# Graph attention: loads over 128 partitions, one block of turns on TensorE, the bias on VectorE, reciprocals on GpSimd

## What was changed

Source rows and logs are loaded into 128 partitions instead of 125 (the last tile of logs still into 125). The first four tiles of logs are loaded in `gat_inputs`, once the expert rows have been gathered. Each head's source rows have a semaphore of their own. The bias of the values is added by VectorE as it takes them out of PSUM, in place of a matmul with ones on TensorE and a copy on ScalarE; the bias is loaded broadcast over 125 partitions. GpSimd makes the reciprocals. TensorE turns all columns of a turn in one block, and then mixes in one block. In the self-attention, the ten semaphores of the turned and copied groups become three.

```diff
@@ attention
-        turned_ok = [b.sem(ctx, f"turned_ok{g}") for g in range(GROUPED)]
-        copied = [b.sem(ctx, f"copied{g}") for g in range(GROUPED)]
+        turned_ok = b.sem(ctx, "turned_ok")
+        copied_a = b.sem(ctx, "copied_by_scalar")
+        copied_v = b.sem(ctx, "copied_by_vector")
...
-                        for g in range(GROUPED):
-                            pe.wait_ge(copied[g], m + 1)
+                        pe.wait_ge(*copied(m, 3))
+                        pe.wait_ge(*copied(m, 4))
@@ gat_inputs
-                sp.dma_start(keep.w_b[:], a["L1_gnn_Wb"].rearrange("(a h) e -> a (h e)", a=1)).then_inc(w_in, 16)
+                sp.dma_start(keep.w_b[:].rearrange("p h e -> p (h e)"),
+                             a["L1_gnn_Wb"].rearrange("(a h) e -> a (h e)", a=1).to_broadcast([P, D])).then_inc(w_in, 16)
 
                 for q, (t0, n) in enumerate(QUADS):
                     sp.wait_ge(got_in[q], 16 * n)
+                for n in range(AHEAD):
+                    load_logs(keep, sp, n)
...
+def load_logs(keep, sp, n):
+
+    t = n % T
+    rows = 128 if t < T - 1 else P
+    sp.dma_start(keep.logs[0:rows, n % AHEAD], keep.log_rows[P * t:P * t + rows, :]).then_inc(keep.logs_in[n % AHEAD], 16)
@@ gat: sync engine
-                            sp.dma_start(src[:, i % 2, h, k], rows[row:row + 1, :].to_broadcast([P, NODES])).then_inc(src_in[i % 2], 16)
+                            sp.dma_start(src[:, i % 2, h, k], rows[row:row + 1, :].to_broadcast([128, NODES])).then_inc(src_in[i % 2][h], 16)
...
                         sp.wait_ge(least_ok, 2 * (n - AHEAD) + 2)
-                    sp.dma_start(logs[:, n % AHEAD], keep.log_rows[P * t:P * t + P, :]).then_inc(logs_in[n % AHEAD], 16)
+                        load_logs(keep, sp, n)
@@ gat: TensorE
-                pe.matmul(product[0:P, 128 * x:128 * x + 128], keep.ones[0:1, 0:P], keep.w_b[0:1, 128 * i:128 * i + 128],
-                          start=True, stop=False)
...
                     if s < N + 2:
                         turn_head(s - 2, 0)
-                    if 3 <= s < N + 3:
-                        mix(s - 3, 0, 5)
+                        turn_head(s - 2, 1)
+                        turn_tail(s - 2)
                     if s >= 4:
                         turn_back(s - 4)
-                    if s < N + 2:
-                        turn_head(s - 2, 1)
                     if 3 <= s < N + 3:
-                        mix(s - 3, 5, T)
-                    if s < N + 2:
-                        turn_tail(s - 2)
+                        mix(s - 3, 0, T)
                     if s - 2 + T < N:
                         products(s - 2 + T)
@@ gat: GpSimd
+                for n in range(N):
+                    k = (2 * n) % KEPT
+                    pool.wait_ge(weight_ok, 2 * n + 2)
+                    if n >= 4:
+
+                        pool.wait_ge(added, n - 3)
+                    pool.tensor_scalar(some[:, n % 4], total[:, k:k + 2], 1e-30, None, ALU.max).then_inc(some_ok, 1)
+                    pool.wait_ge(some_ok, n + 1)
+                    pool.tensor_tensor(share[:, n % 4], some[:, n % 4], minus_one[:], ALU.pow).then_inc(share_ok, 1)
@@ gat: VectorE (values was ScalarE's, as a copy, ahead of its first turn and after turns 3, 7 and 9)
+                def values(i, g):
+
+                    t0, w = QUADS[g]
+                    v.wait_ge(product_ok, 3 * i + g + 1)
+                    if g == 0 and i >= 2:
+                        v.wait_ge(mixed_ok, T * (i - 1))
+                    bias = keep.w_b[:, 2 * i:2 * i + 2].rearrange("p h e -> p (h e)").unsqueeze(1).to_broadcast([P, w, 128])
+                    v.tensor_tensor(w_now[:, i % 2, t0:t0 + w], product[0:P, 0:128 * w].rearrange("p (t e) -> p t e", t=w), bias,
+                                    ALU.add).then_inc(w_now_ok, 1)
...
-                    v.tensor_scalar(share[:, n % 2], total[:, k:k + 2], 1e-30, None, ALU.max).then_inc(share_ok, 1)
-                    v.wait_ge(share_ok, 2 * n + 1)
-                    v.reciprocal(share[:, n % 2], share[:, n % 2]).then_inc(share_ok, 1)
-                    v.wait_ge(share_ok, 2 * n + 2)
+                    v.wait_ge(share_ok, n + 1)
...
+                    if s == 0:
+                        for g in range(3):
+                            values(0, g)
+                    if 2 <= s:
+                        i, t = divmod(s - 2, T)
+                        if i + 1 < PAIRS and t in (3, 7, 9):
+                            values(i + 1, t // 4)
```

More of the change, by code:

```diff
@@ L34 @@
 NEVER = 1e30
+AHEAD = 4
 SLOT = 128
@@ L678, in kept_at, with copied @@
             return probs_t[:, m % 2, s0:s0 + 4, g % 2]
+        def copied(m, g):
+            if g in (2, 3):
+                return copied_v, 2 * m + g - 1
+            return copied_a, 3 * m + (1, 2, None, None, 3)[g]
         def turned_at(m, g):
@@ L756, in turn @@
                     if g >= 2:
-                        pe.wait_ge(copied[g - 2], m + 1)
+                        pe.wait_ge(*copied(m, g - 2))
                     elif m > 0:
-                        pe.wait_ge(copied[g + 3], m)
+                        pe.wait_ge(*copied(m - 1, g + 3))
                     elif g == 0:
@@ L764, in turn @@
                         ins = pe.transpose(to[:, P * x:P * x + P], probs[:, m % 2, h, P * s:P * s + P], keep.ident[0:P, 0:P])
-                    ins.then_inc(turned_ok[g], 1)
+                    ins.then_inc(turned_ok, 1)
                 def mix(m, s0, s1):
@@ L834, in copy @@
                         act.wait_ge(mixed_ok, m - 1)
-                    act.wait_ge(turned_ok[g], m + 1)
-                    act.activation(kept_at(m, g), turned_at(m, g).rearrange("p (s d) -> p s d", s=4), ACT.Copy).then_inc(copied[g], 1)
+                    act.wait_ge(turned_ok, GROUPED * m + g + 1)
+                    act.activation(kept_at(m, g), turned_at(m, g).rearrange("p (s d) -> p s d", s=4), ACT.Copy).then_inc(copied_a, 1)
                 def exp(n, h):
@@ L889, in copy @@
                         v.wait_ge(mixed_ok, m - 1)
-                    v.wait_ge(turned_ok[g], m + 1)
-                    v.tensor_copy(kept_at(m, g), turned_at(m, g).rearrange("p (s d) -> p s d", s=4)).then_inc(copied[g], 1)
+                    v.wait_ge(turned_ok, GROUPED * m + g + 1)
+                    v.tensor_copy(kept_at(m, g), turned_at(m, g).rearrange("p (s d) -> p s d", s=4)).then_inc(copied_v, 1)
                 def mixed_copy(m):
@@ L1543, in gat @@
     DEPTH = 3
-    AHEAD = 4
     KEPT = 16
@@ L1547, in gat @@
         own = keep.own
-        src = b.sb(ctx, "src_halves", [P, 2, 2, 2, NODES])
-        logs = b.sb(ctx, "logs", [P, AHEAD, NODES])
+        src = b.sb(ctx, "src_halves", [128, 2, 2, 2, NODES])
+        logs, logs_in = keep.logs, keep.logs_in
         units = keep.units
@@ L1554, in gat @@
         total = b.sb(ctx, "gat_total", [P, KEPT])
-        share = b.sb(ctx, "gat_share", [P, 2, 2])
+        share = b.sb(ctx, "gat_share", [P, 4, 2])
+        some = b.sb(ctx, "gat_some", [P, 4, 2])
+        minus_one = b.sb(ctx, "minus_one", [P, 2])
+        some_ok = b.sem(ctx, "some_ok")
+        minus_ok = b.sem(ctx, "minus_ok")
         mean_t = b.sb(ctx, "gat_mean_t", [128, 2, P])
@@ L1560, in gat @@
         product = b.ps(ctx, "gat_product", [128, 512])
-        src_in = [b.sem(ctx, f"src_in{u}") for u in range(2)]
-        logs_in = [b.sem(ctx, f"logs_in{u}") for u in range(AHEAD)]
+        src_in = [[b.sem(ctx, f"src_in{u}{h}") for h in range(2)] for u in range(2)]
         leaky_ok = b.sem(ctx, "leaky_ok")
@@ L1610, in weight @@
                     k = (2 * n + h) % KEPT
+                    if h == 0 and n >= 8:
+                        act.wait_ge(share_ok, n - 7)
                     act.wait_ge(least_ok, 2 * n + h + 1)
@@ L1627, in copy_head @@
                                    heads[0:P, h, :, 0:4 * P].rearrange("p a (s d) -> p a s d", s=4), ACT.Copy).then_inc(head_copied[h], 1)
[L1629 to L1636, removed]
                 def copy_mean(n):
@@ L1642, in copy_mean @@
                     act.activation(mean_t[:, n % 2], mixed[:, n % 2, 0:P], ACT.Copy).then_inc(mean_t_ok, 1)
-                for g in range(3):
-                    values(0, g)
                 for s in range(1, N + 4):
@@ L1657, in _ @@
                         copy_tail(s - 2)
-                        i, t = divmod(s - 2, T)
-                        if i + 1 < PAIRS and t in (3, 7, 9):
-                            values(i + 1, t // 4)
             @block.tensor
@@ L1713, in products @@
                                         keep.w_s[:, c, 2 * i:2 * i + 2].rearrange("p h e -> p (h e)"),
-                                        start=False, stop=(c == C - 1))
+                                        start=(c == 0), stop=(c == C - 1))
                     if x == 3 or t == T - 1:
@@ L1722, in _ @@
                         turn_head(s - 2, 0)
-                    if 3 <= s < N + 3:
-                        mix(s - 3, 0, 5)
```

(36 more changed lines are left out.)

## The program it belongs to

```python
def _L1_gnn_ref(x, edge_index, Ws, Wb, a_w, a_b):      # 1250 nodes, 20000 edges, 8 heads of 64
    v_src, v_tgt = (edge_index[0], edge_index[1])
    for h in range(Ws.shape[0]):
        Wx = x @ Ws[h] + Wb[h]
        s = Wx[v_tgt] @ a_w[h, :d] + Wx[v_src] @ a_w[h, d:] + a_b[h]
        s = jax.nn.leaky_relu(s, negative_slope=0.2)
        alpha = _segment_softmax(s, v_tgt, n)
        outs.append(jax.ops.segment_sum(alpha[:, None] * Wx[v_src], v_tgt, num_segments=n))
    return jnp.stack(outs, axis=1).reshape(n, -1)
```

## The kernel as it stood

| what | value |
|---|---|
| time, median of three | 1915.87 us |
| profiled execution: its time, its span | 1916.15 us, 1914.4 us |
| TensorE busy | 1672.2 us, 87% |
| VectorE busy | 918.8 us, 48% |
| ScalarE busy | 603.2 us, 32% |
| VectorE, `leaky` (L1746): busy, idle just before | 117.9 us, 24.8 us |
| VectorE, `shifted` (L1753): busy, idle just before | 113.5 us, 27.5 us |
| TensorE, `mix` (L1695): busy, idle just before | 104.8 us, 30.0 us |
| mean granted TensorE clock | 0.936 |

### One profiled run, no edit

One profiled execution on the slowest core, in us unless ns is written; L12 is line 12 of the kernel. 1 busy time (PEld: TensorE's weight loads), 2 busy tenths in 40 slices (PEclk: granted clock), 3 DMA queues, 4 the chain that ended last, 5 costly groups with the idle time before them and its releaser, 6 DMA issues. The chain is left out here.

```text
span 1914.4 us, 27122 instructions
## 1 busy us (share of the span) xinstructions
PE 1672.2 (87%) x9341; PEld 1060.6 (55%) x9342; DVE 918.8 (48%) x1850; ACT 603.2 (32%) x1126; POOL 80.8 (4%) x102
## 2 busy tenths in 40 slices
PE   0897999799999999793999999999953869999788
PEld 0565444447676767561444444444422758888645
DVE  3999536625464646372111111111106468999651
ACT  0222321115453545310201101011101357788631
POOL 0000001000000000222000000000020000000020
PEclk9998999899999999885999999999985589999978
DMA  6000120100000000314543247330031333332010
GB/s 198 6 2 17 74 111 1 37 13 1 12 1 12 2 1 1 139 78 156 205 192 115 108 160 274 154 115 11 17 69 29 115 131 136 132 131 104 11 50 4
DMA packets 80339, 149.60 MB, mean 78 GB/s; under 512 B 28481, under 2 KB 36825, under 8 KB 76153
## 3 DMA queue, kind: packets, MB, share of 16 engines
q1 hardware_dynamic: 70729, 134.04, 19.3%
q10 hardware_dynamic: 5040, 9.18, 1.4%
q0 software_dynamic: 4480, 5.14, 1.2%
HBM read 127.45 MB, written 20.87 MB: 77 GB/s over the span
## 5 line engine op out<-in xcount | busy, mean ns | idle before, releaser
L1271 PE MATMUL up<-w,y 128*128 x544 | 239.8, 599 | 6.1 <-issue 4.5
L1294 PE MATMUL down<-w,o 128*128 x544 | 238.1, 596 | 3.2 <-ACT o L1332 3.2
L1332 ACT ACTIVATE o<-hid_turned,b_now 128x128 f32<-128x128 f32 x272 | 72.2, 416 | 414.3 <-PE hid_turned L1281 414.2
L1271 PEld LDWEIGHTS up<-w,y 128*128 128x128 f32 x544 | 102.7, 191 | 133.3 <-issue 133.3
L1294 PEld LDWEIGHTS down<-w,o 128*128 128x128 f32 x544 | 102.6, 191 | 126.5 <-issue 126.5
L303 PE MATMUL sums<-hot_src,hot_dst 128*125 128x512 bf16 (+1 forms) x600 | 113.5, 345 | 53.0 <-DVE hot_src L286 53.0
L1370 DVE COPY y<-up 128x512 f32<-128x512 f32 x68 | 47.1, 692 | 223.6 <-PE up L1271 223.6
L877 DVE TENSOR_SCALAR_CACHE_REDUCE probs<-scores 125x1250 f32<-125x1250 f32 x80 | 113.6, 1457 | 73.8 <-PE scores L746 73.8
L1695 PE MATMUL gat_mixed<-y,w_now 125*64 125x125 f32 x1600 | 104.8, 277 | 30.0 <-DVE res L1767 29.1
L1746 DVE SCALAR_TENSOR_TENSOR units<-src_halves,own_halves 125x1250 f32<-125x1250 f32 x80 | 117.9, 1516 | 24.8 <-DMA src_halves<-fifths_rows 23.3
L1753 DVE CUSTOM_DVE_ANT_0 units<-units,logs 125x1250 f32<-125x1250 f32 x80 | 113.5, 1457 | 27.5 <-DMA logs<-log_rows 27.5
(11 more groups left out here) (292 smaller groups left out, 2207.5 us busy)
## 6 DMA issues: line engine op xcount, KB each, us to landing
w<-in_L_ffn_W SPq DMA_DIRECT2D x16, 4096.0 KB, 15.0
logs<-log_rows SPq DMA_DIRECT2D x40, 610.4 KB
log_rows<-log_part SPq DMA_DIRECT2D x10, 610.4 KB
src_halves<-halves_rows SPq DMA_DIRECT2D x8, 610.4 KB
src_halves<-fifths_rows SPq DMA_DIRECT2D x8, 610.4 KB
slots_in<-zeros SPq DMA_DIRECT2D x1, 4608.0 KB, 26.4
y<-slots_in ACTq DMA_DIRECT2D x18, 256.0 KB, 2.8
slots_out<-y ACTq DMA_DIRECT2D x17, 256.0 KB, 2.1
```

The lines of the kernel that those rows point to most:

```text
L1271: ins = pe.matmul(up[:, f % 2], rows_t[:, c], w[:, c, 512 * f:512 * f + 512], start=(c == 0), stop=(c == C - 1))
L1294: ins = pe.matmul(down[:], hid_t[:, f], w[:, f], start=(f == 0), stop=(f == FB - 1))
```

## Forecast, written ahead of the run

The prediction took VectorE to bound the last graph attention. Gains of 32, 5 and 8 us less 2 us for the wider bias load, about 43 us, gave 1873 us, between 1858 and 1890.

## On the chip

Change in run time: -2.1%.

The changed kernel takes 1874.84 us (median of four runs, 1873.76 to 1879.16) against 1915.61 us before: 0.9785 of it, 95% interval 0.9774 to 0.9797, 41 us less. The profiled execution of after is the longest of the four, 1879.16 us with a span of 1877.4 us; between the two profiles the difference is 37.0 us.

What follows compares the result with a forecast made beforehand.

Steps and rivals of the forecast that it cites:

- VectorE bounds the stage; TensorE is nearly full and no longer binds after: Last graph attention, about 1487 to 1805 us: VectorE limits; TensorE, 47.32 of 50 us busy, loses a bias matmul and switches a turn.
- 32 us gained up to the fifth turn: Start of the last graph attention: of 40 us of VectorE's waiting for source rows and logs, 32 us come back.
- 14 had been expected: Last graph attention: VectorE's first turn was to start some 14 us earlier with source rows loaded over 128 partitions.
- the last product group is ready nearer 1508 us: Graph attention's start, TensorE at half clock: last product group ready near 1508 instead of 1517.72 us without the bias matmuls.
- the forecast's own 0.37 us: Products on TensorE at the graph attention's start: each bias matmul taken out was counted as 0.37 us.
- 5 us of later waits: Graph attention, 1600 to 1650 us: most of the 5 us a stretch that VectorE idles goes, counted as 5 us gained.
- 8 us of shorter operations: Steady turns of the graph attention: VectorE loses two small operations a turn and gains bias additions, net 8 us gained.
- The forecast's 16 less 7: VectorE's steady turns: 16 us saved in 40 turns at 0.4 us each, less 7 us for twelve bias additions.
- 2 us lost to the wider bias load: Start of the graph attention stage: the wider bias load delays it by perhaps 2 us.
- The attention's fewer semaphores are worth nothing: Self-attention: fewer semaphores counted as no gain, since its TensorE shows no gap at those waits.
- The strongest way to end slower: Graph attention turns: GpSimd's operations and TensorE's waits on ScalarE's copies cost over 1 us a turn, about 1925 us; slower 0.03.
- the sum, 43 us: Whole kernel: 32 + 5 + 8 - 2, about 43 us gained.

## Looking back

### Why the prediction was right in its sum, and wrong in three of its terms

The main cause is the width of the loads. Over 125 partitions the source rows came at 124 GB/s with a DMA share of 0.31, about five engines of sixteen; over 128 partitions they came at 384 GB/s with a share of 1.00. The kernel before with nothing but wider loads took 1887.79 us instead of 1918.33 on the same chip, 30.5 us less, and the changed kernel with 125 partitions put back took 1899.52, some 23 us more than the change by the ratios. The early load of four logs is not needed for it: with the width alone no wait for logs was left. What that load and the separate semaphores of the heads add was not run. The two figures and those below don't add up to 41 us, since what one wait gives back another partly takes.

The Trainium skill, "DMA: Bandwidth & Descriptors", section "Why a DMA increments its semaphore by 16 and not by 1", says that such a transfer runs on the largest number of engines up to 16 that divides the slowest dimension of both its sides; by this rule I estimate 5 for 125 rows and 16 for 128. The shares of 0.31 and 1.00 agree.

Point by point:

- *VectorE bounds the stage; TensorE is nearly full and no longer binds after.* Right, with a correction: before, the two were almost equal limits. VectorE's own turn was 6.41 us. With only the loads widened, where no wait for logs let TensorE catch up, every turn with products from the fifth on took 6.59 or 6.60 us, and TensorE was busy for 60.00 of 60 us from 1640 us on. Before the change such turns stand only between 1565 and 1618 us. Over ten turns with products the mean was 6.60 us with only the loads widened, 6.57 with the reciprocals put back on VectorE (13 us more than the change), 6.70 with TensorE's old list put back (27 us more), and 6.16 in the changed kernel. The GpSimd reciprocals and the shorter TensorE list were both needed to shorten the turn.
- *32 us gained up to the fifth turn.* Mis-sized: 21.3 us. The waits for transfers went as forecast: counted from the scaled halves the first turn began 14.8 us sooner, where 14 had been expected, and the fifth turn's wait was gone. But the step "the last product group is ready nearer 1508 us" failed: its last part came out of PSUM at 1519.93 us, 6.7 of it by the later start below. (By the forecast's own 0.37 us for each of twenty bias matmuls it would have been 1510; the 32 us are nowhere worked out.) VectorE's bias additions stood behind its whole first turn, so the first came at 1509.86 us, and TensorE, done with the first four tiles, stood 9.53 us before it could reuse the bank. With the three additions spread over the first turn the kernel took 1867.0 us, 9 us under the change.
- *5 us of later waits and 8 us of shorter operations.* Mis-sized the other way: from the fifth turn to the last it was 21.1 us. All later waits for logs went, 9.0 us (27.5 less 1.9 and 16.6, both in the first five turns), where the forecast had counted one of two. The two small operations gave 0.4 us a turn, 14 us in 35 turns, of which nine bias additions took back 4.5 (turns of 6.60 or 6.34 us instead of 6.01). The forecast's 16 less 7 is 9, not 8. The rest, some 2.6 us, fits what TensorE had added to VectorE's turns before: eight of 6.59 or 6.60 us instead of 6.41, and one wait of 0.8 us. I had counted nothing for it.
- *2 us lost to the wider bias load.* Mis-sized: the weight products began 6.5 us later, at 1443.59 instead of 1437.12 us, and the delay lasted to the scaled halves (6.7 us). With the wait for the bias taken off them, and the load left where it was, they began at 1437.91.
- *The attention's fewer semaphores are worth nothing.* Right: its exponentials start last at 778.5 us before and 778.6 after.
- *The strongest way to end slower was GpSimd, and TensorE's single block, holding VectorE up.* Neither did. GpSimd's first operation took 2.25 us in the median and 0.21 at the shortest, but VectorE's turn without additions took 6.01 us, the 6.41 less the 0.40 that the two operations had taken. TensorE's mixing waited for ScalarE's copies for 4.4 us in all, and VectorE was busy for 50.00 of 50 us.

That the sum, 43 us, met the 41 us between the medians (37.0 between the two profiles, by which the terms are judged here) is luck: the misses nearly cancel, 11 us too much at the start and 4.5 too little for the bias load, against 8 too little in the steady turns and 3.4 us of a shorter end that I had not counted. The shorter end goes with TensorE's list: with the old list put back it was 3.0 us longer again. The last block's 2.1 us more goes with TensorE's granted clock, not with the change: from 20 to 30 us into that block it was 0.50 after and 0.67 before, with the same work. Of the six other kernels run, the two with 0.50 there took 107.2 and 107.3 us for the block, and the four with 0.67, the changed kernel with its additions spread among them, took 104.5 to 105.2. Why the clock differed is not shown.

### What to carry to other kernels

Look at the DMA share while an engine waits for a transfer: here a share of 0.31, while VectorE stood 23.34 us for its loads, was the mark of a transfer whose shape kept engines out, and three rows more tripled its rate. When work moves to another engine, look at its place in that engine's order, not only at its length: a bias addition of 0.69 us cost 9 us, because it stood behind a whole turn whose weights TensorE could take up only after the products that waited for the addition. And when two engines are both full in a stage, shortening one of them alone brings little: turns of 6.57 or 6.70 us against 6.60 with neither, and 6.16 with both.

### What the hardware showed that I had not expected

- Small operations on GpSimd stretch beside a busy VectorE: on 125 x 2 elements the maximum took 0.23 us at 1511.58 us, while VectorE stood, and 2.25 in the median, and the power 0.70 at the shortest and 1.79 in the median. VectorE pays nothing for it that shows: in a turn its scores and logs operations start 2.86, 1.38 and 1.38 us apart, with GpSimd's operations and with the reciprocals put back on VectorE. (Its recorded lengths vary a little: the scores took 1516 ns in the mean before, 1529 in the changed kernel, and 1517 with the additions spread and the same operations on GpSimd.) The Trainium skill, "SBUF — State Buffer", section "SBUF: two separate sides", says that an operation of VectorE with two inputs in SBUF and one of GpSimd that reads SBUF need the same pair of ports: whichever starts first locks it for the whole instruction, and the other one blocks. The stretch on GpSimd agrees; a block of VectorE shows in no run here.
- The granted clock was not steady in the same work. The first 32 matmuls of products took 5.39 us in the changed kernel, at a granted 0.68, and 6.73 us at 0.54 with its loads put back over 125 partitions. The next 32, after TensorE's stand of 9.53 us, took 6.50 us at 0.56; with the additions spread, after a stand of 0.78 us, they took 3.76 us at 1.00. Before the change TensorE was busy for 19.31 of 20 us from 1490 us on, with the bias matmuls between the products, and was granted 0.50. The two levels are 1.2 GHz (0.50) and 2.4 GHz (1.00); a figure between them is a mean over both. The runs don't settle why it was low before.
